# Two-layer graph kernel on one core: the first group's transposes tile by tile, h1's turn one chunk ahead, one copy ahead in row 1

## Chip, cores and metric
One core of a Trainium2 chip. The metric is the device time of one execution in microseconds (us); lower is better. Three runs of the kernel before took 1801.19, 1801.26 and 1804.86 us.

## What is computed
```python
h = relu(layernorm(x))                       # x: 4096 x 512
node_att = softmax(h @ node_w, axis=0)
e = (h @ edge_w) @ (h @ edge_w).T            # 4096 x 4096
e = where(adj > 0, e, -9e15)
combined = node_att * softmax(e, axis=1)
x = x + (adj * combined) @ (h @ weight) + bias
h1 = relu(layernorm(x))
x = x + relu((adj @ h1) @ weight1)
```

## The kernel before
The order of the work is written out by hand. Each engine has its own instruction stream and they meet in semaphores: TensorE (PE), VectorE (DVE), ScalarE (ACT), GpSimd (POOL), and SyncE (SP), which issues all the DMAs in one queue, in its program's order. 4096 rows are 32 row tiles of 128 (`TILES`), 4096 columns are 8 chunks of 512 (`CHUNKS`). Every product is made of three f16 products of a high and a low part: ScalarE makes the high part of a value (`*_hi`), VectorE subtracts it from the value and so makes the low part (`*_lo`).

**Groups (to about 180 us).** 4 row tiles make a group; there are 8 groups. VectorE gathers layernorm's statistics (`bn_stats`, `gather_variances`), GpSimd makes the rough 1/sqrt (`rough`, L605), VectorE refines it (`newton_step`, L869 to L876) and writes the 4 tiles of `h` (`normalise`, L899). In group 0 TensorE transposes `h` through the PSUM tensor `banks` (`transpose_h`, L1247), in 4 banks, one for each 128 of the 512 columns (k); ScalarE (`hT_hi`, L636) and VectorE (`hT_lo`, L911) make its parts, and TensorE multiplies (`project`, L1241). `edge_lo(k)` makes the low part of a quarter of `edge_w` on VectorE, from `stage_edge` (in the trace `s_lo`) and the high part, in `shared`. L864 is the helper `lo_of` that serves `edge_lo`, `gT_lo`, `p_lo` and others.

**Stages (about 180 to 1365 us).** Stage i works on row tile i. TensorE makes the scores of the chunks c >= i // 4 (`make_scores`, L1241), and sends their transposes out for the rows below (`raw_of` on ScalarE, L695; `transpose_scores` on TensorE, L1247; `copy_scoresT` on ScalarE, L703; `store_scoresT` on SP, L474). The chunks c < i // 4 come from there (`load_scores`, L430). VectorE masks (`mask_scores`, L1040) and takes the row's maximum (`neg_max`, L1135), ScalarE makes the exponential (`exp_part`, L687), VectorE multiplies by adj (`times_adj`, L1049). `p_hi_of` (ACT, L727) and `p_lo_of` (DVE) put a chunk's probabilities into a stage buffer, SP transposes it by DMA (`transpose_probs`, L448), and in the next stage TensorE multiplies (`add_products`, L1325). The halves of the adjacency rows are 1 MB loads (`load_adj`, L409), and ScalarE casts them (`cast_adj`, L681). VectorE masks up to 4 chunks of row i + 1 during stage i.

**h1 (a chain beside it, two to three rows behind).** In stage i VectorE starts with `make_x1(i - 2)` (L1102), which needs `x_sb` with the bias added: SP loads it (`next_x`, L412), GpSimd adds (`add_bias`, L614). Then come the statistics, `normalise1`, `h1_hi_of` (ACT, L733), `h1_lo_of` (DVE, L1081) and the DMA transpose `transpose_h1` (SP, L454) into `h1T`. TensorE uses it in `make_y` (L1241), in the following stage between chunks 2 and 3 of `add_products`; `make_y(29)` comes after chunk 1 of the last row's.

p and h1 share the stage buffers (3, from row 24 on 4, from row 28 on 6). `stages()` gives each turn the buffer that was used longest ago; a turn waits for the DMA transpose of the one that had it (`stage_free`). `H1_AFTER` says after which chunk h1 has its turn, in this table, on SP and on VectorE:

```python
                for c in range(CHUNKS):
                    transpose_probs(i, c)
                    ...
                    if c == H1_AFTER and i >= 2:
                        transpose_h1(i - 2)
                    ...
                    if i + 1 < TILES and c < (i + 1) // SUPER:
                        load_scores(i + 1, c)
                    ...
                    if c == 4 and i >= 2:
                        next_x(i - 1)
```

**Last part (1365 us to the end).** TensorE multiplies adj by y (L1375), row tile by row tile.

Of the kernel before, what the change touches and what calls it, by code (L numbers as in the profile page):

```python
# [7 lines left out]
P = 128  # L8
N, D = 4096, 512
TILES = N // P  # L10
KD = D // P
# [103 lines left out]

PASSED = 2

H1_AFTER = 5

@functools.lru_cache(None)
# [35 lines left out]
def wait_from(engine, semaphore, value):  # L157

    if isinstance(value, int) and value <= 0:
        return  # L160
    engine.wait_ge(semaphore, value)

def build_program(nc, x, adj, weight, bias, node_w, edge_w, weight1, out):
# [12 lines left out]
    with ExitStack() as ctx:  # L177
# [446 lines left out]
        def _(act):  # L624
# [50 lines left out]
            def cast_adj(i, q):  # L675

                n = 2 * i + q // 2
                act.wait_ge(ring_in[n % RING], (n // RING + 1) * 16)
                wait_from(act, penalty_made, i * QUARTERS + q - 1)
                wait_from(act, adj_16_out[q % 2], min(2 * i + q // 2, 2 * EARLY) * 16)  # L680
                nc.scalar.activation(adj_16[:, q % 2], ring[n % RING][:, q % 2 * QW:(q % 2 + 1) * QW], ACT.Copy).then_inc(adj_16_made, 1)  # L681
# [59 lines left out]
            def step(i):  # L741
# [21 lines left out]
                    copy_scoresT(i, CHUNKS - 2)  # L763
                exp_part(i, 3)
                if i == 0:
                    cast_adj(1, 1)
                p_hi_of(i, 1)
                if 0 < i < TILES - 1:
                    cast_adj(i + 1, 0)
                if i == 0:  # L770
                    raw_of(1, 0)
                p_hi_of(i, 2)
                if i == 0:
                    copy_scoresT(i, CHUNKS - 1)
# [14 lines left out]
                    copy_scoresT(1, 2)  # L789
                if i >= 3:  # L790
                    y_hi_of(i - 3)
                if i == 1:
                    raw_of(2, 0)
                p_hi_of(i, 5)
                if i == 1:
                    raw_of(2, 1)
                    copy_scoresT(2, 0)
                if i >= 2:
                    h1_hi_of(i - 2)
                p_hi_of(i, 6)  # L800
                if i == 1:
                    raw_of(2, 2)
# [58 lines left out]
        def _(dve):  # L861
# [116 lines left out]
            dve.wait_ge(stats_made, GT)  # L978
            gather_variances(0)
            edge_lo(0)  # L980
            normalise(0, 0)
            for k in range(KD):
                hT_lo(0, k, 0)
                if k + 1 < KD:
                    edge_lo(k + 1)
            dve.wait_ge(xg_in[1], 16)
            gather_stats(1, 1)
            project(0, 0, 1, 16)
# [245 lines left out]
        def _(pe):  # L1234
# [15 lines left out]

            def transpose_h(g, k, slot):
                pe.wait_ge(h_made, g * GT + GT)
                if g:
                    wait_from(pe, hT_lo_made, g * KD + k - 1)
                transposed(hT_ps[k % 2] if g else hT0_ps[k], lambda t: hg[slot][:, t, k * P:(k + 1) * P], hT_done)

            def support(j, slot, t):
                wait_from(pe, s_lo_made, j - 1)
# [24 lines left out]
                    support(g * GT + t, slot, t)  # L1283

            pe.wait_ge(ident_made, 2)
            for k in range(KD):
                transpose_h(0, k, 0)
            for g in range(GROUPS - 1):
                project(g, g % 2)
            project(GROUPS - 1, 2, supports=False)  # L1290
# [157 lines left out]
```

## Time and profile before
| | |
|---|---|
| median of three runs | 1801.26 us |
| profiled execution, its time | 1797.18 us |
| its span | 1795.4 us |
| TensorE busy | 1767.3 us (98%) |
| VectorE busy | 986.6 us (55%) |
| ScalarE busy | 722.7 us (40%) |
| GpSimd busy | 70.7 us (4%) |
| SP's DMA queue, share of 16 engines | 79.9% |
| granted TensorE clock, mean | 0.999 |

The span is the part of the execution that the trace covers, from the first to the last instruction. A row of the timeline has the start in us from the span's start, the length, engine, line, operation, out<-in, shapes, count, and in brackets the idle time of the engine before it and what ended it. PEld is TensorE's weight load, SPq an issue in SP's queue. The length of an issue is SP's own time; it grows when the queue is full. Instructions of an engine overlap a little at their ends: a row of 0.69 us is followed by the next after 0.60 us.

### The profile page before, as it was taken

How to read it: one execution, taken by the hardware profiler on the slowest of the kernel's cores; microseconds unless marked ns; L12 is line 12 of the kernel's file. 1: busy time of each engine (PE TensorE's matmuls, PEld its weight loads, DVE VectorE, ACT ScalarE, POOL GpSimd, SP SyncE). 2: the span in 40 equal slices, each digit the busy share in tenths (PEclk: the TensorE clock that was granted, in tenths of full speed). 3: DMA queues.
4: the chain of work that ended last, by engine and by line, in shares of the span. 5: the costliest groups of instructions: out<-in, count | busy, mean ns of one | idle time of the engine just before them, and what ended most of it. 6: DMA issues, size and time to landing. Idle time of an engine off the chain costs nothing.

```text
span 1795.4 us, 23426 instructions
## 1 busy us (share of the span) xinstructions
PE 1767.3 (98%) x8522; PEld 841.3 (47%) x8522; DVE 986.6 (55%) x2106; ACT 722.7 (40%) x1133; POOL 70.7 (4%) x80
## 2 busy tenths in 40 slices
PE   6999999999999999999999999999899999999999
PEld 3444455445544444444444444444344444444444
DVE  7776466566566666766666667776751333330000
ACT  3333555444445554546446454554421222230000
POOL 1000000000000000000000000000000000000000
PEclk9999999999999999999999999999999999999999
DMA  5434299877777789997998999999989999999300
GB/s 199 99 78 111 75 223 223 206 181 187 186 187 186 197 209 214 225 223 194 216 219 198 237 220 221 235 241 223 248 178 270 300 319 319 311 314 223 88 18 24
DMA packets 596316, 360.07 MB, mean 201 GB/s; under 512 B 470768, under 2 KB 535024, under 8 KB 583920
## 3 DMA queue, kind: packets, MB, share of 16 engines
q1 hardware_dynamic: 596208, 358.69, 79.9%
q8 instruction: 60, 0.98, 0.2%
q14 instruction: 48, 0.39, 0.1%
HBM read 161.22 MB, written 82.05 MB: 135 GB/s over the span
## 4 chain that ended last, share of the span: by engine, by line
PE 83%; DVE 6%; issue 4%; ACT 3%; SPq 2%; DMA 2%; POOL 0%; DVEq 0%; ACTq 0%; POOLq 0%
PE banks L1241 29%; PE banks L1325 26%; PE banks L1375 25%; PE banks L1247 3%; ACT probs L687 2%; SPq L448 1%; DMA probs<-scores_scratch 1%; DVE probs L1049 1%; DVE shared L864 1%; DVE probs L1040 1%; DMA x_sb<-in_x 1%; ACT shared L727 0%; DVE shared L1010 0%; DVE scoresT_sb L864 0%; DVE gT_lo L864 0%
## 5 line engine op out<-in xcount | busy, mean ns | idle before, releaser
L1325 PE MATMUL banks<-s_hi,arena 128*128 128x512 f16 x2048 | 627.4, 379 | 0.0
L1325 PE MATMUL banks<-s_lo,arena 128*128 128x512 f16 x1024 | 388.1, 379 | 0.0
L1325 PEld LDWEIGHTS banks<-s_hi,arena 128*128 128x128 f16 x2048 | 200.3, 98 | 233.4 <-issue 0.2
L864 DVE SCALAR_TENSOR_TENSOR shared<-probs,shared 128x512 f16<-128x512 f32 x236 | 163.9, 698 | 92.9 <-ACT shared L727 92.8
L1241 PE MATMUL banks<-gT_hi,gT_lo 128*128 128x512 f16 (+1 forms) x576 | 209.7, 366 | 0.0
L1241 PE MATMUL banks<-gT_lo,gT_hi 128*128 128x512 f16 (+1 forms) x576 | 209.7, 366 | 0.0
L1241 PE MATMUL banks<-gT_hi 128*128 128x512 f16 (+1 forms) x576 | 209.4, 366 | 0.0
L1049 DVE TENSOR_TENSOR probs<-probs,arena 128x512 f32<-128x512 f32 x256 | 175.8, 687 | 42.2 <-ACT probs L687 41.8
L727 ACT ACTIVATE shared<-probs 128x512 f16<-128x512 f32 x236 | 145.4, 628 | 124.8 <-DMA arena<-shared 109.6
L1375 PE MATMUL banks<-gT_hi,arena 128*128 128x512 f16 x512 | 194.0, 379 | 0.0
L1375 PE MATMUL banks<-gT_lo,arena 128*128 128x512 f16 x512 | 194.0, 379 | 0.0
L1375 PE MATMUL banks<-gT_hi,s_hi 128*128 128x512 f16 x512 | 194.0, 379 | 0.0
L1375 PE MATMUL banks<-gT_lo,s_hi 128*128 128x512 f16 x512 | 194.0, 379 | 0.0
L687 ACT ACTIVATE probs<-probs,neg_max 128x512 f32<-128x512 f32 (+2 forms) x128 | 145.7, 1143 | 62.4 <-DVE neg_max L1135 62.4
L1040 DVE CUSTOM_DVE_ANT_0 probs<-banks,shared 128x512 f32<-128x512 f32 (+3 forms) x144 | 93.8, 656 | 111.3 <-PE banks L1241 107.2
L1197 DVE TENSOR_REDUCE odd_half<-s_lo 128x1 f32<-128x2048 uint16 x32 | 73.2, 2286 | 148.4 <-DMA s_lo<-in_adj 148.4
L1325 PEld LDWEIGHTS banks<-s_lo,arena 128*128 128x128 f16 x1024 | 100.2, 98 | 113.2
L695 ACT ACTIVATE shared<-banks 128x512 f32<-128x512 f32 (+2 forms) x130 | 73.3, 564 | 192.3 <-PE banks L1247 156.7
L681 ACT ACTIVATE shared<-arena 128x1024 bf16<-128x1024 f32 x128 | 133.9, 1047 | 25.9 <-DMA adj_scratch<-shared 17.5
L830 ACT ACTIVATE shared<-s_lo 128x2048 bf16<-128x2048 f32 x32 | 61.1, 1911 | 166.9 <-DMA s_lo<-in_adj 166.9
L1205 DVE TENSOR_TENSOR s_lo<-s_lo,probs 128x512 f32<-128x512 f32 x32 | 22.1, 692 | 181.9 <-ACT s_lo L837 169.9
L1241 PE MATMUL banks<-w_hl,h1T 128*128 128x512 f16 x384 | 89.8, 384 | 6.4 <-DMA h1T<-shared 6.3
(99 smaller groups left out, 1660.6 us busy)
## 6 DMA issues: line engine op xcount, KB each, us to landing
arena<-in_adj SPq DMA_DIRECT2D x64, 1024.0 KB, 6.3
s_lo<-in_adj SPq DMA_DIRECT2D x32, 1024.0 KB, 9.6
scores_scratch<-scoresT_sb SPq DMA_DIRECT2D x112, 256.0 KB, 2.7
probs<-scores_scratch SPq DMA_DIRECT2D x112, 256.0 KB, 3.6
adj_scratch<-shared SPq DMA_DIRECT2D x64, 256.0 KB, 5.7
adj_scratch<-shared SPq DMA_DIRECT2D x32, 512.0 KB, 5.0
x_sb<-in_x SPq DMA_DIRECT2D x32, 256.0 KB, 3.4
x_scratch<-x_sb SPq DMA_DIRECT2D x32, 256.0 KB, 5.9
```

Of the source, the lines that this page charges most:

```text
L681: nc.scalar.activation(adj_16[:, q % 2], ring[n % RING][:, q % 2 * QW:(q % 2 + 1) * QW], ACT.Copy).then_inc(adj_16_made, 1)
L687: nc.scalar.activation(piece, piece, ACT.Exp, bias=neg_max[:, :], scale=1.0 / E_SCALE, accum_out=chunk_sum[:, i % 2, g:g + 1]).then_inc(ex ...
L695: nc.scalar.activation(raw[:, a:CW], score_ps[computed(i, c) % SCORE_BANKS][:, a:CW], ACT.Copy).then_inc(raw_made, 1)
L727: nc.scalar.activation(stage[slot][:, 0], probs[:, c * CW:(c + 1) * CW], ACT.Copy, scale=P_SCALE).then_inc(pT_hi_made, 1)
L830: nc.scalar.activation(late_16[:, n % 2], late_adj[n % 2], ACT.Copy).then_inc(late_16_made, 1)
L864: nc.vector.scalar_tensor_tensor(out=to, in0=src, scalar=scale, in1=hi, op0=ALU.mult, op1=ALU.subtract).then_inc(made, 1)
L1040: nc.vector.tensor_tensor_reduce(piece[:, a:CW], piece if c < R else score_ps[computed(i, c) % SCORE_BANKS][:, a:CW], penalty[:, c // 2 % ...
L1049: nc.vector.tensor_tensor(piece, piece, ring[n % RING][:, c % 4 * CW:(c % 4 + 1) * CW], ALU.mult).then_inc(probs_made, 1)
L1197: nc.vector.tensor_reduce(out=odd_half[:, k:k + 1], in_=late_adj[n % 2].bitcast(mybir.dt.uint16)[:, 0:2 * HALF:2], axis=AX.X, op=ALU.max). ...
L1241: last = nc.tensor.matmul(bank, stationary(a, k), moving(b, k), start=(k == 0 and n == 0), stop=(k == KD - 1 and n == 2))
L1325: last = nc.tensor.matmul(att_ps[i % 2], pT[:, c, h, b, :], s[:, j, :], start=(j == 0 and m == 0), stop=(j == TILES - 1 and m == 2))
L1375: last = nc.tensor.matmul(banks[:, slot * GT + t, :], adjT_grp[slot][t][:, j * P:(j + 1) * P], y[:, place(j), :], start=(j == 0 and m == 0 ...
```

## The change
Five edits. `H1_AFTER` becomes 4, so in the table of buffers, on SP and on VectorE h1's turn comes after chunk 4 and not after chunk 5. On ScalarE `h1_hi_of` goes ahead of `p_hi_of(i, 5)` by hand. `raw_of(1, 0)` goes ahead of `cast_adj(1, 1)` and `p_hi_of(0, 1)`. On VectorE `edge_lo(1)` goes ahead of `normalise(0, 0)`, and `edge_lo(2)` and `edge_lo(3)` between it and the first `hT_lo`. On TensorE the transposes of group 0 are ordered by tile (t) and not by bank (k), each tile waiting for its own `h_made`; a bank's `hT_done` comes with its last tile.

```diff
-H1_AFTER = 5
+H1_AFTER = 4
...
                 if i == 0:
+                    raw_of(1, 0)
                     cast_adj(1, 1)
                 p_hi_of(i, 1)
                 if 0 < i < TILES - 1:
                     cast_adj(i + 1, 0)
-                if i == 0:
-                    raw_of(1, 0)
                 p_hi_of(i, 2)
...
                 if i >= 3:
                     y_hi_of(i - 3)
+                if i >= 2:
+                    h1_hi_of(i - 2)
                 if i == 1:
                     raw_of(2, 0)
                 p_hi_of(i, 5)
...
-                if i >= 2:
-                    h1_hi_of(i - 2)
                 p_hi_of(i, 6)
...
             gather_variances(0)
             edge_lo(0)
+            edge_lo(1)
             normalise(0, 0)
+            edge_lo(2)
+            edge_lo(3)
             for k in range(KD):
                 hT_lo(0, k, 0)
-                if k + 1 < KD:
-                    edge_lo(k + 1)
...
             pe.wait_ge(ident_made, 2)
-            for k in range(KD):
-                transpose_h(0, k, 0)
+            for t in range(GT):
+                pe.wait_ge(h_made, t + 1)
+                for k in range(KD):
+                    last = nc.tensor.transpose(hT0_ps[k][:, t * P:(t + 1) * P], hg[0][:, t, k * P:(k + 1) * P], ident[:, :])
+                    if t == GT - 1:
+                        last.then_inc(hT_done, 1)
```

VectorE's first instructions, before (`shared<-s_lo,shared` is `edge_lo`, `probs<-banks,probs` is `hT_lo`):

```order
L977 BN_STATS stats<-arena 128x6 x4
L889 BN_AGGR moments<-stats 128x2 x4
L892 TENSOR_SCALAR var_eps<-moments 128x4
L864 SCALAR_TENSOR_TENSOR shared<-s_lo,shared 128x512
L869 TENSOR_TENSOR newton<-rough 128x4
L871 TENSOR_TENSOR newton<-newton,var_eps 128x4
L873 TENSOR_SCALAR newton<-newton 128x4
L876 TENSOR_TENSOR rstd<-newton,rough 128x4
L899 TENSOR_SCALAR arena<-arena,moments,rstd 128x512 x4
L911 SCALAR_TENSOR_TENSOR probs<-banks,probs 128x512
L864 SCALAR_TENSOR_TENSOR shared<-s_lo,shared 128x512
L911 SCALAR_TENSOR_TENSOR probs<-banks,probs 128x512
```

And now (the lines of this part are one lower):

```order
L976 BN_STATS stats<-arena 128x6 x4
L888 BN_AGGR moments<-stats 128x2 x4
L891 TENSOR_SCALAR var_eps<-moments 128x4
L863 SCALAR_TENSOR_TENSOR shared<-s_lo,shared 128x512 x2
L868 TENSOR_TENSOR newton<-rough 128x4
L870 TENSOR_TENSOR newton<-newton,var_eps 128x4
L872 TENSOR_SCALAR newton<-newton 128x4
L875 TENSOR_TENSOR rstd<-newton,rough 128x4
L898 TENSOR_SCALAR arena<-arena,moments,rstd 128x512 x4
L863 SCALAR_TENSOR_TENSOR shared<-s_lo,shared 128x512 x2
L910 SCALAR_TENSOR_TENSOR probs<-banks,probs 128x512 x4
```

Two `edge_lo` stand ahead of the Newton step, two ahead of the first `hT_lo`, and the four `hT_lo` stand in a row.

SP's queue in a late stage (i = 26), from the issue of `transpose_probs(26, 4)` on, before (L474 is a store of transposed scores, L430 `load_scores`, L412 `next_x`, L454 `transpose_h1`):

```order
L448 DMA_TRANSPOSE arena<-shared 128x8x128
L474 DMA scores_scratch<-scoresT_sb 128x4x128
L430 DMA probs<-scores_scratch 128x512
L412 DMA x_sb<-in_x 128x512
L448 DMA_TRANSPOSE arena<-shared 128x8x128
L454 DMA_TRANSPOSE h1T<-scoresT_sb 128x8x128
L430 DMA probs<-scores_scratch 128x512
L448 DMA_TRANSPOSE arena<-shared 128x8x128
```

And now:

```order
L448 DMA_TRANSPOSE arena<-shared 128x8x128
L474 DMA scores_scratch<-scoresT_sb 128x4x128
L454 DMA_TRANSPOSE h1T<-shared 128x8x128
L430 DMA probs<-scores_scratch 128x512
L412 DMA x_sb<-in_x 128x512
L448 DMA_TRANSPOSE arena<-scoresT_sb 128x8x128
L430 DMA probs<-scores_scratch 128x512
L448 DMA_TRANSPOSE arena<-shared 128x8x128
```

h1's transpose has moved ahead of three issues: the load of the scores' chunk 4, the load of `x_sb` and the transpose of chunk 5.

## Rows read from the trace of the kernel before

**Rows 1.** Waits of TensorE: us in total, times, longest us
```profile
PE banks L1241 <- DMA h1T<-shared: 6.3, 3, 3.0
PE banks L1247 <- ACT shared L695: 2.4, 1, 2.4
```

**Rows 2.** Timeline of all engines, 7 to 21 us
```profile
7.96 0.69 DVE L864 SCALAR_TENSOR_TENSOR shared<-s_lo,shared 128x512 f16<-128x512 f32 x1
8.04 1.50 POOL L605 TENSOR_TENSOR rough<-var_eps,half 128x4 f32<-128x4 f32 x1 [6.36 <-DVE var_eps L892]
...
10.37 1.91 DVE L899 TENSOR_SCALAR arena<-arena,moments,rstd 128x512 f32<-128x512 f32 x4
...
12.43 3.58 PE L1247 MATMUL banks<-ident,arena 128*128 128x128 f32 x16 [12.43 <-DVE arena L899]
...
14.18 0.69 DVE L911 SCALAR_TENSOR_TENSOR probs<-banks,probs 128x512 f16<-128x512 f32 x1 [1.90 <-ACT probs L636]
...
18.38 2.46 DVE L884 BATCH_NORM_STATS2 stats<-arena 128x6 f32<-128x512 f32 x4
```

**Rows 3.** The same timeline, GpSimd's second and third rough
```profile
21.84 2.29 DVE L864 SCALAR_TENSOR_TENSOR arena<-s_hi,arena 128x2048 f16<-128x2048 f32 x1
...
22.01 2.99 POOL L605 TENSOR_TENSOR rough<-var_eps,half 128x4 f32<-128x4 f32 x1 [12.47 <-DVE var_eps L892]
...
35.89 1.01 POOL L605 TENSOR_TENSOR rough<-var_eps,half 128x4 f32<-128x4 f32 x1 [10.89 <-DVE var_eps L892]
```

**Rows 4.** Timeline of ScalarE and TensorE, 220 to 231 us
```profile
220.05 1.05 ACT L681 ACTIVATE shared<-arena 128x1024 bf16<-128x1024 f32 x1
...
221.51 0.37 ACT L695 ACTIVATE shared<-banks 128x256 f32<-128x256 f32 x1
...
229.24 0.60 ACT L703 ACTIVATE scoresT_sb<-banks 128x512 f32<-128x512 f32 x1 [3.12 <-DMA scores_scratch<-scoresT_sb]
...
230.25 0.59 ACT L695 ACTIVATE shared<-banks 128x512 f32<-128x512 f32 x1
...
230.89 0.66 PE L1247 MATMUL banks<-ident,shared 128*128 128x128 f32 x4
```

**Rows 5.** Waits of VectorE from 850 to 1070 us, those for TensorE
```profile
DVE probs L1040 <- PE banks L1241: 9.7, 8, 2.1
```

**Rows 6.** Waits of VectorE from 1100 to 1310 us, those of make_x1
```profile
DVE x_sb L1102 <- POOL x_sb L614: 9.4, 4, 2.5
...
DVE x_sb L1102 <- issue: 6.0, 3, 2.2
```

**Rows 7.** Timeline of SP and VectorE in stage 26, around the load of x
```profile
1179.30 0.39 SPq L412 DMA_DIRECT2D x_sb<-in_x  x1
...
1181.12 1.64 SPq L454 DMA_TRANSPOSE h1T<-scoresT_sb  x1
...
1184.42 0.75 DVE L1102 SCALAR_TENSOR_TENSOR x_sb<-banks,row_fac,x_sb 128x512 f32<-128x512 f32 x1 [2.45 <-POOL x_sb L614]
```

**Rows 8.** Timeline of the last stages; the last row: windows, granted clock, DMA share, GB/s
```profile
1218.46 0.69 DVE L1040 CUSTOM_DVE_ANT_0 probs<-probs,shared 128x512 f32<-128x512 f32 x1 [1.45 <-DMA probs<-scores_scratch]
...
1291.94 4.02 SPq L448 DMA_TRANSPOSE arena<-shared  x1
...
1302.05 4.45 PE L1241 MATMUL banks<-w_hl,h1T 128*128 128x512 f16 x12 [2.95 <-DMA h1T<-shared]
...
1305.35 0.69 DVE L1040 CUSTOM_DVE_ANT_0 probs<-probs,shared 128x512 f32<-128x512 f32 x1 [0.97 <-DMA probs<-scores_scratch]
...
1318.65 1.29 SPq L448 DMA_TRANSPOSE arena<-scoresT_sb  x1
...
1321.99 1.28 SPq L454 DMA_TRANSPOSE h1T<-shared  x1
...
1325.36 2.76 PE L1241 MATMUL banks<-w_hl,h1T 128*128 128x512 f16 x12 [0.73 <-DMA h1T<-shared]
...
1302.05:1306.04 3.99, 3.99 (x11) 1.52 (x12) 2.88 (x10) 0.00 (x0) 0.00 (x0) 0.57 1.15 268
```

More of the change, by code:

```diff
@@ L1252, in transpose_h @@
                 pe.wait_ge(h_made, g * GT + GT)
-                if g:
-                    wait_from(pe, hT_lo_made, g * KD + k - 1)
-                transposed(hT_ps[k % 2] if g else hT0_ps[k], lambda t: hg[slot][:, t, k * P:(k + 1) * P], hT_done)
+                pe.wait_ge(hT_lo_made, g * KD + k - 1)
+                transposed(hT_ps[k % 2], lambda t: hg[slot][:, t, k * P:(k + 1) * P], hT_done)
             def support(j, slot, t):
```

## The prediction
> **What bounds the kernel now.** I read the waits of TensorE first. TensorE is busy for 98% of the span and no other engine for more than 55%, so only its idle stretches can shorten the kernel. It sits idle 12.43 us before its first instruction [rows 2], and in [rows 1] 2.4 us for ScalarE's copy `raw` (L695) and 6.3 us, in three waits, for `h1T`, the transposed input of a `make_y`. Those are the three places that the change touches. What each wait is worth depends on what stands behind it, so I next read the timeline around each.
>
> **Start, the work now.** In [rows 2] VectorE (DVE) makes the group's four `h` tiles in 1.91 us from 10.37. TensorE begins at 12.43, when the last is there, and needs 3.58 us for 16 transposes, which is 0.21 us each. VectorE reads the first result at 14.18. From there to 18.38 it works without a break: four `hT_lo` and three `edge_lo`, seven of 0.60 us.
>
> **Start, the change.** The 16 transposes become 4 per tile, and the first can run from about 10.9. At 0.21 us each they take longer than the tiles (1.91 us for four), so TensorE paces itself: 16 are done at 10.9 + 3.4 = 14.3. But a bank's `hT_done` now comes with the last tile. The first bank is complete after 13 transposes, at 10.9 + 13 x 0.21 + 0.2 = 13.9, where ScalarE began at about 13.5 before. So `hT_lo` begins at 14.6 instead of 14.2, but then four of 0.60 us follow with no `edge_lo` between, and VectorE is free at 17.0 instead of 18.4: **-1.4 us**, if everything ahead is as it was.
>
> It is not. `edge_lo(1)` is put into VectorE's wait for `rough`, which GpSimd (POOL) makes. In [rows 2] that instruction took 1.50 us and ended 0.89 us after `edge_lo(0)`. In [rows 3] the same instruction took 2.99 us beside a 2.29 us `lo_of` on `w_hl`, again ending 0.9 us after it, and 1.01 us in a later group, where VectorE's inputs came from a bank. I read this as GpSimd standing still while VectorE reads two inputs from SBUF. A second such instruction then either holds GpSimd for another 0.6 us or is itself held behind it. Either way `newton_step` starts 0.6 to 0.7 us later, and with it the tiles and everything above. Taken: -1.4 + 0.7 = **-0.7 us**. Bounds: -1.4, if GpSimd loses nothing, and +1.0, which is -0.7 plus the 1.7 us that twelve matmuls lose at the lower clock (below), if TensorE's clock rises later than here. The later `edge_lo` (2, 3) go into VectorE's wait between 12.3 and 14.2 and cost nothing. If that cover were gone they would cost 1.2 us.
>
> The Trainium skill, in "SBUF — State Buffer", section "Who interferes with whom", says that a VectorE instruction with two SBUF inputs contends with a GpSimd instruction that reads SBUF, and that whoever is first blocks the other. That speaks against this placement. By that rule the term is -0.7, without it -1.4. The durations above agree with it.
>
> **The raw copy.** TensorE's wait of 2.4 us [rows 1] ended when `raw_of(1, 0)` was made, at 221.51 + 0.37 [rows 4]. The copy now stands ahead of `cast_adj` and `p_hi(1)`, so it runs at 220.05, where `cast_adj` ran, and TensorE goes on 1.46 us earlier. What is late next? Three chunks on, TensorE's transpose at 230.89 starts 0.05 us after `raw_of(1, 3)` is made (230.25 + 0.59). It has no slack. That copy stood behind `copy_scoresT(1, 1)`, which had waited 3.12 us for a store's landing. SyncE (SP) issues that store behind a transpose of chunk 2, which waits for `p_lo(2)`. And `p_lo(1)`, with all behind it on VectorE, comes up to 0.37 us later, since `p_hi(1)` now has the copy, which takes that long, ahead of it. So TensorE's head start is used up at 230.9 and 0.3 us is lost: **+0.3 us**, bounds -1.5 (the gain stays) and +0.5.
>
> **h1 one chunk ahead.** The `make_y` of the last stages wait for `h1T`: TensorE's work from one to the next (22.6 us from 1302.05 to where the last wait began, [rows 8]) is shorter than the stage of the other engines. Beyond stage 24 nothing on VectorE waits for TensorE any more: [rows 5] has 9.7 us of such waits from 850 to 1070 and [rows 6] is what it waits for after 1100. So from there TensorE follows, and only the **last** `h1T` before the end of the stages counts: `make_y(29)` at 1325.36, issued at 1321.99. Waits ahead of it are filled up again. `h1T` is now issued behind chunk 4's transpose, at 1318.65 + 1.29 + 0.05 = 1320.0: **-2.0 us**, bounds -2.8 and -1.3 (two steps of SyncE, or one).
>
> The price is paid on SyncE's queue. In each stage `next_x`, the load of `x_sb`, stood ahead of `h1T` [rows 7]; now `h1T` stands ahead of it, and of `load_scores(4)`. GpSimd adds the bias when `x_sb` lands, and VectorE's `make_x1` waits for that, with the next row's masks behind it. In [rows 6] that wait is 9.4 us in four plus 6.0 us in three, some 2.2 us each, in seven stages running; in [rows 7] VectorE idles 2.45 us at 1184.42. So where nothing later waits longer, each stage grows by what the load is put back. By transfer that is 0.26 MB (eight 128 x 128 f16 blocks) at 268 GB/s [rows 8], or 1.0 us; by SyncE's issue it is 1.3 us, a transpose at 1318.65, to 1.64 us, `h1T` in [rows 7]. I take 1.1, since the DMA share there is over 1 and transfers queue. It counts fully in three stages, in which VectorE runs from `make_x1` to `neg_max` without another wait. In the four after that a wait for `load_scores(6)` follows, 1.45 us in the first and 0.97 in the last [rows 8], and hides it but for 0.1. Sum 3 x 1.1 + 0.1 = **+3.4 us**. Bounds: 0, if something else holds `make_x1` as long, and 3 x 1.7 + 3 x 0.3 + 0.7 = +6.7.
>
> In the stages before the 24th I cost the move at nothing: VectorE waits for TensorE there [rows 5], up to 2.1 us at a time, and this covers 1.1. If that cover were gone, each such stage would cost TensorE nothing at once, but bring forward the stage from which it follows.
>
> **Sum.** -0.7 + 0.3 - 2.0 + 3.4 = **+1.0 us**. The profiled execution took 1797.18 us (span 1795.4), so it would be 1798.2. The median of the three runs is 4.1 us above that execution, and on it the forecast is 1802.3 us. About 0.2%, 3.6 us, is what a measurement of this kernel can tell from no change (its own runs spread by that).
>
> **Rivals.**
> - *The load of x was not what held VectorE.* Then the 3.4 falls away and the sum is -2.4: 1798.9 us. For it: other transfers land around the same time. Against: the releaser named in [rows 7] is the bias addition. Chance 0.20.
> - *All three gains stand.* -1.4 - 1.5 - 2.0 = -4.9: 1796.4 us. It needs GpSimd untouched and a store that lands earlier. Chance 0.07.
> - *The lower clock in the last wait.* In [rows 8], after the 2.95 us wait that ended at 1302.05, twelve matmuls took 4.45 us where twelve take 2.76, and the granted clock of that stretch was 0.57 on the mean, so mostly at the 1.2 GHz level. It cost 1.7 us, but the next wait hid it. By my sum the last wait grows from 0.73 to about 3 us and nothing hides it there: +2.7, 1804.0 us. The skill's "TensorE: Matmul & The Clock Gate", section "Part 1: The HAM clock gate (the "warmup" mystery)", says that the throttled state is the default and activity releases it; by it this is a matter of luck from run to run. Chance 0.18.
> - *The other side: SyncE's queue costs more.* If `h1T` in its new place blocks SyncE for 1.7 us in each stage, since the queue is full there, the stages grow by 6.7 and the sum is +4.3: 1805.6 us, slower. It decides from 6.0 us on, about 1.6 us per stage. For it: chunk 4's transpose just ahead needed 4.02 us to issue at 1291.94 [rows 8]. Chance 0.15.
>
> **How the numbers follow.** The forecast has 0.40. Faster by over 0.2%: 0.07, and 0.08 of the first rival where start or copy gain too, together 0.15. Slower: 0.15, and 0.05 of the clock's case, together 0.20. Within 0.2%: 0.65. The range runs from 1797.0, between the first two rivals, to 1806.8, the fourth with part of the clock's loss.
>
> **What would show it.** GpSimd's first `rough` (or `edge_lo(1)`) should be 0.6 us longer; if not, the start gains 1.4. TensorE's wait at 219.5 should be about 1 us and a new one should stand near 224 or 231. In the last stages `make_x1` should wait 3.3 us instead of 2.2 and `neg_max` should come 3 us later by row 28. `make_y(29)` should wait 2 to 4 us. A distance from `neg_max` 24 to 31 that has not grown makes the forecast wrong.

## Result, and the profile after

| | before | changed |
|---|---|---|
| median, run alternately (14 runs each) | 1801.74 us | 1805.44 us |
| lowest to highest | 1797.66 to 1805.7 | 1801.88 to 1807.85 |
| ratio, 95% interval | | 1.0023 (1.0014 to 1.0033) |
| profiled execution (its span) | 1797.18 (1795.4) | 1805.31 (1803.5) |

The change makes the kernel slower by about 4.1 us (2.5 to 5.9), just over what can be told from no change. The profiled executions are 8.1 us apart, because that of before was 4.6 us below its median and that of the change at its own. A second profile of before took 1798.95 us.

The waits of TensorE in the changed kernel, which answer to [rows 1] (us in total, times, longest):

```profile
PE banks L1241 <- DMA h1T<-scoresT_sb: 6.4, 2, 3.6
PE banks L1247 <- ACT shared L695: 4.9, 7, 1.6
PE banks L1241 <- DMA h1T<-shared: 1.9, 2, 1.7
```

The waits for `h1T` were meant to shrink and have grown from 6.3 to 8.3 us: TensorE waits more at the end because VectorE, which it follows there, has become slower.

**Start.** The same timeline as [rows 2]:

```profile
7.96 1.02 POOL L605 TENSOR_TENSOR rough<-var_eps,half 128x4 f32<-128x4 f32 x1 [6.28 <-DVE var_eps L891]
8.50 1.37 DVE L863 SCALAR_TENSOR_TENSOR shared<-s_lo,shared 128x512 f16<-128x512 f32 x2 [0.62 <-ACT shared L627]
9.79 0.15 DVE L868 TENSOR_TENSOR newton<-rough 128x4 f32<-128x4 f32 x1
...
10.58 1.92 DVE L898 TENSOR_SCALAR arena<-arena,moments,rstd 128x512 f32<-128x512 f32 x4
...
11.27 3.65 PE L1288 MATMUL banks<-ident,arena 128*128 128x128 f32 x16 [11.27 <-DVE arena L898]
...
14.94 2.48 DVE L910 SCALAR_TENSOR_TENSOR probs<-banks,probs 128x512 f16<-128x512 f32 x4 [1.25 <-ACT probs L636]
...
17.34 2.46 DVE L883 BATCH_NORM_STATS2 stats<-arena 128x6 f32<-128x512 f32 x4
```

TensorE begins 1.16 us earlier, and VectorE's next group at 17.34 instead of 18.38, 1.04 us earlier. GpSimd's `rough` took 1.02 us and not 1.50: here it began before VectorE, which waited for ScalarE until 8.50. The Newton step is 0.22 us later, although `rough` was 0.48 us shorter: now the second quarter stands ahead of it.

**Raw copy.** TensorE and ScalarE at chunk 3 of row 1, [rows 4] after the change:

```profile
229.47 0.59 ACT L695 ACTIVATE shared<-banks 128x512 f32<-128x512 f32 x1
...
230.12 0.66 PE L1247 MATMUL banks<-ident,shared 128*128 128x128 f32 x4 [0.87 <-ACT shared L695]
```

The transpose that started at 230.89 starts at 230.12, 0.77 us earlier, where the start had given 1.04 or 1.05. The copy's head start of 1.46 us is gone by here, in new waits, and against this one profile of before it even loses 0.3 us. But the second profile of before, which has the copy in its old place, waits at the same transpose too:

```profile
232.22 0.66 PE L1247 MATMUL banks<-ident,shared 128*128 128x128 f32 x4 [0.92 <-ACT shared L695]
```

From `neg_max` of row 0 to this transpose it is 18.00 us in the first profile of before, 19.04 in the second, 18.28 in the change and 19.24 with the raw copy alone. So neither the +0.3 us nor the wait of 0.87 us can be put down to the copy.

**Late stages.** VectorE's waits from 1100 to 1310 us, to be read beside [rows 6]:

```profile
DVE x_sb L1102 <- POOL x_sb L614: 13.6, 4, 4.1
DVE probs L1040 <- DMA probs<-scores_scratch: 11.9, 9, 2.7
...
DVE x_sb L1102 <- issue: 7.3, 2, 3.7
...
DVE x_sb L1102 <- PE banks L1328: 3.9, 1, 3.9
```

`make_x1` waits 24.8 us in seven stages, where it waited 15.4. The window is the same, the stages are not quite: over the seven stages in which before waits, the change waits 26.6 us. The row behind SyncE's part of it is stage 26 again ([rows 7]):

```profile
1182.26 3.27 SPq L448 DMA_TRANSPOSE arena<-shared  x1
1185.57 0.58 SPq L474 DMA_DIRECT2D scores_scratch<-scoresT_sb  x1
1186.25 1.28 SPq L454 DMA_TRANSPOSE h1T<-shared  x1
...
1187.58 0.57 SPq L430 DMA_DIRECT2D probs<-scores_scratch  x1
1188.25 0.39 SPq L412 DMA_DIRECT2D x_sb<-in_x  x1
...
1193.54 0.75 DVE L1102 SCALAR_TENSOR_TENSOR x_sb<-banks,row_fac,x_sb 128x512 f32<-128x512 f32 x1 [4.06 <-POOL x_sb L614]
```

From the end of chunk 4's transpose to the issue of `x_sb` it is 2.72 us, where it was 1.27; h1's transpose is 1.28 us. VectorE idles 4.06 us instead of 2.45.

And the last wait, with the windows' row of the stretch behind it (us, busy times, then granted clock, DMA share, GB/s), against [rows 8]:

```profile
1328.67 1.29 SPq L454 DMA_TRANSPOSE h1T<-scoresT_sb  x1
...
1331.81 4.45 PE L1241 MATMUL banks<-w_hl,h1T 128*128 128x512 f16 x12 [3.58 <-DMA h1T<-scoresT_sb]
```

```profile
1332.63:1336.05 3.42, 3.42 (x9) 1.22 (x8) 0.75 (x1) 0.00 (x0) 1.26 (x1) 0.50 1.09 221
```

TensorE was idle for 3.58 us, and then its granted clock was at the 1.2 GHz level for 3.42 us. The twelve matmuls took 4.45 us instead of 2.76, and nothing after them waits: 1.7 us are lost.

To see where the chain stretches I use the starts of `neg_max` (L1135, one for each row) and of `make_y(29)`. The first column is the start of `neg_max` of row 0 from the span's start, the others are distances, all in us:

| profile | row 0 | rows 0 to 3 | 3 to 21 | 21 to 31 | row 31 to make_y(29) |
|---|---|---|---|---|---|
| before | 212.89 | 111.36 | 683.73 | 298.91 | 18.47 |
| before, second profile | 213.18 | 112.89 | 683.74 | 298.91 | 18.41 |
| changed | 211.84 | 113.65 | 683.87 | 306.18 | 16.27 |

The two profiles of before agree in the last three columns to 0.1 us. That is closer than such profiles mostly are: in the experiments below, kernels with h1 and `x_sb` in their old places took 297.33, 298.90 and 300.68 us from row 21 to 31. So the change's profile loses 7.3 us between rows 21 and 31, of which some 2 us either way may be variation, and gains 2.2 at the last `h1T`. Row by row, against the first profile, the 7.3 is +1.3 and +1.5 (rows 22, 23), +0.2 (24), +0.9, +2.1 and +1.7 (25 to 27), and -0.5 in all for 28 to 31.

### The profile page after: what moved, and what is told of

Read it like the earlier page. It is cut to its first block, busy times and chain, and to the rows that moved or that the text cites. A ratio compares the mean times of both kernels' runs of the same rounds, so it can differ in the third digit from the quotient of the medians.

```text
span 1803.5 us, 23426 instructions
## 1 busy us (share of the span) xinstructions
PE 1770.5 (98%) x8522; PEld 841.4 (47%) x8522; DVE 996.6 (55%) x2106; ACT 721.1 (40%) x1133; POOL 72.9 (4%) x80
## 4 chain that ended last, share of the span: by engine, by line
PE 78%; DVE 7%; issue 4%; DMA 4%; ACT 3%; SPq 3%; POOL 1%; DVEq 0%; ACTq 0%; POOLq 0%
PE banks L1241 27%; PE banks L1378 25%; PE banks L1328 24%; PE banks L1247 3%; ACT probs L687 2%; DVE shared L863 1%; DMA x_sb<-in_x 1%; SPq L448 1%; DVE probs L1049 1%; DVE probs L1040 1%; DMA arena<-shared 1%; SPq L454 1%; DVE shared L1010 1%; ACT shared L727 1%; DVE scoresT_sb L863 1%
## 5 line engine op out<-in xcount | busy, mean ns | idle before, releaser
L863 DVE SCALAR_TENSOR_TENSOR shared<-probs,shared 128x512 f16<-128x512 f32 x238 | 173.7, 733 | 145.7 <-ACT shared L727 145.6
L681 ACT ACTIVATE shared<-arena 128x1024 bf16<-128x1024 f32 x128 | 133.8, 1046 | 34.8 <-DMA adj_scratch<-shared 29.9
```

The lines of the kernel that those rows point to most:

```text
L863: nc.vector.scalar_tensor_tensor(out=to, in0=src, scalar=scale, in1=hi, op0=ALU.mult, op1=ALU.subtract).then_inc(made, 1)
```

## Experiments

Each kernel ran alternately with before on one chip, in five rounds, the second profile of before apart. The chip was not the same for all of them, so each time is set against before's beside it. "Change" is the kernel as changed.

### The three parts alone

The h1 part (H1_AFTER and ScalarE's order):

```diff
-H1_AFTER = 5
+H1_AFTER = 4
...
+                if i >= 2:
+                    h1_hi_of(i - 2)
                 if i == 1:
                     raw_of(2, 0)
                 p_hi_of(i, 5)
```

> The kernel before with h1's turn one chunk ahead alone (table, SP, VectorE, ScalarE). Theory (the load of x_sb behind h1's transpose lengthens each late stage by 1.5 to 2 us, and stage 3 by over 1 us): slower than before by 4 to 6 us, more than the whole change, which also has the start's gain of 1 us; make_x1 waits 3.6 to 4 us in stages 25 to 31 where it waited 1.9 to 2.5; neg_max of row 31 comes 7 to 9 us later. Rival (the change's loss is from start or raw copy, or from a clock that happens to fall): within 1 us of before.

Measured: 1808.89 us (1802.15 to 1813.9, 6 runs), ratio 1.0052 (1.0032 to 1.0071), +9.4 us (5.8 to 12.8), more than the 4 to 6 expected. The whole loss and more lies in this part. Its profiled execution, 1803.15 us, was near its fastest. Its chain from row 21 to 31 took 302.89 us, 4.0 more than before's, and from row 31 to `make_y(29)` 16.25. VectorE's waits in it:

```profile
DVE x_sb L1102 <- POOL x_sb L614: 16.5, 5, 3.8
...
DVE x_sb L1102 <- issue: 7.2, 2, 3.6
```

So the same wait has grown as in the change, to 23.7 us. In the rows from 21 to 31 it shows as 4.0 us in this profile and as 7.3 in the change's. The profile is 5.7 us below this kernel's own median, and what the slower executions lose beyond it was not profiled.

The start part:

```diff
             edge_lo(0)
+            edge_lo(1)
             normalise(0, 0)
+            edge_lo(2)
+            edge_lo(3)
...
-            for k in range(KD):
-                transpose_h(0, k, 0)
+            for t in range(GT):
+                pe.wait_ge(h_made, t + 1)
```

> The kernel before with group 0 transposed tile by tile and edge_lo moved, alone. Theory: TensorE's first product ends 1 us earlier and everything behind keeps that: 1 us faster than before (0.5 to 1.4). Rival (TensorE's clock rises later because its early work has gaps): no gain or up to 1.7 us slower, with matmuls 0.43 us apart in the first product.

Measured: 1798.64 us, ratio 0.9992 (0.9982 to 1.0002), -1.4 us. `neg_max` of row 0 stood at 211.72.

The raw copy alone:

```diff
                 if i == 0:
+                    raw_of(1, 0)
                     cast_adj(1, 1)
                 p_hi_of(i, 1)
```

> The kernel before with raw_of(1, 0) ahead of cast_adj(1, 1) and p_hi_of(0, 1), alone. Theory: the wait of 2.4 us near 219 shrinks to 1.0, and 0.3 us is lost in the end at TensorE's transpose near 231, which waits for raw_of(1, 3): within 0.5 us of before, neg_max of row 1 some 0.3 us later. Rival (the gain stays): 1.4 us faster.

Measured: 1798.35 us, ratio 0.9991 (0.9979 to 1.0002), -1.6 us. Neither small part can be told from no change. The three sum to +6.4 us, and the whole change measured +4.1; with their intervals these agree.

### The load of x ahead of h1's transpose

```diff
+                    if c == 4 and i >= 2:
+                        next_x(i - 1)
                     if c == H1_AFTER and i >= 2:
                         transpose_h1(i - 2)
...
-                    if c == 4 and i >= 2:
-                        next_x(i - 1)
```

> The whole change, but with next_x issued ahead of transpose_h1 (and of load_scores(4)) in SP's queue. Theory: the late stages are as long as before or 0.3 us shorter, make_x1 waits 2.3 us or less there, h1T stays 2 us ahead in its stage, so make_y(29) starts 2 to 3 us earlier than before: 2 to 4 us faster than before, 6 to 8 faster than the change. Rival (what lengthens the stages is h1's transpose ahead of the scores' load, or ScalarE's and VectorE's order, not the load of x): as slow as the change, within 1 us.

Measured: 1794.81 us (1792.89 to 1796.19), ratio 0.9971 (0.9959 to 0.9983): 5.2 us faster than before (3.1 to 7.4), beyond the 2 to 4 expected, with h1's transpose still one chunk ahead. From row 21 to 31 it took 296.25 us. VectorE's waits from 1100 to 1310, and SyncE's queue in stage 26:

```profile
DVE probs L1040 <- DMA probs<-scores_scratch: 23.1, 18, 3.5
...
DVE x_sb L1102 <- POOL x_sb L614: 5.5, 4, 1.4
...
DVE x_sb L1102 <- issue: 3.7, 3, 1.2
```

```profile
1178.54 0.58 SPq L474 DMA_DIRECT2D scores_scratch<-scoresT_sb  x1
1179.21 0.45 SPq L412 DMA_DIRECT2D x_sb<-in_x  x1
1179.76 1.24 SPq L454 DMA_TRANSPOSE h1T<-shared  x1
...
1183.78 0.75 DVE L1102 SCALAR_TENSOR_TENSOR x_sb<-banks,row_fac,x_sb 128x512 f32<-128x512 f32 x1 [1.36 <-POOL x_sb L614]
```

With one issue moved past two others `make_x1` waits 1.36 us in that stage, not 4.06. What the change loses is the place of this load. Of the 15.6 us that `make_x1` no longer waits between 1100 and 1310 us, 11.2 are waited for the scores instead (23.1 us against 11.9). Here `x_sb` stands ahead of the scores of chunk 4 too, where the kernel before has it behind them; what that alone gives was not run.

### h1's transpose behind the load of x

Chunk 4 in the order scores, `x_sb`, h1's transpose:

```diff
-                    if c == H1_AFTER and i >= 2:
-                        transpose_h1(i - 2)
...
                     if c == 4 and i >= 2:
                         next_x(i - 1)
+                    if c == H1_AFTER and i >= 2:
+                        transpose_h1(i - 2)
```

> The whole change, with chunk 4's order on SyncE's queue as scores, x_sb, h1's transpose: x_sb stands again where the kernel before has it (right behind the scores of chunk 4), and h1's transpose is still one chunk earlier than before, now the last of the chunk. Theory (what the change pays is only that h1's transpose, 1.3 us of the queue, stands ahead of the scores of chunk 4 and of x_sb): the chain from neg_max of row 21 to row 31 is within 1.5 us of before's 298.9, and with h1T's landing still 1 to 2 us earlier against the chain and the start's 0.6 to 1 us the time is 1794 to 1798, that is 2 to 5 us below the change as made paired with before at about 1798. Rival (any transpose that is issued a chunk earlier shortens the room of the queue for T5 and the scores of chunk 5, whatever stands ahead): the chain stays 5 us or more longer than before's, and the time is 1801 to 1806.

Measured: 1797.52 us, ratio 0.9986 (0.9975 to 0.9997), -2.5 us. The chain from row 21 to 31 took 301.57 us, 2.7 above before's: outside the 1.5 expected and far from the rival's 5. From row 31 to `make_y(29)` it was 17.34, so 1.1 of the 2.2 us stay gained. The loss of the change is gone with h1's transpose still a chunk early. The 2.7 us are little more than the 1.8 by which the start part alone, with no h1 moved, stands above before. So it is the order of three issues within chunk 4 that decides, and the earlier turn alone costs little. Which of the two loads behind h1's transpose, `x_sb` or the scores of chunk 4, costs how much is not separated by this run, which puts both back; the one above moved `x_sb` alone.

### The load of x one chunk later, in the kernel before

```diff
-                    if c == 4 and i >= 2:
+                    if c == 5 and i >= 2:
                         next_x(i - 1)
```

> The kernel before with x_sb issued one chunk later, after h1's transpose of chunk 5, and nothing else changed. Theory (what the change costs in the late stages is the place of x_sb's load, not h1's earlier turn itself): make_x1's waits grow by 2 us and more in each of the last ten stages, and the time is slower than before by 8 to 25 us, with no h1 moved. Rival (the earlier turn of h1's transpose delays something else, adj or PE's own order): x_sb has slack, and the time is slower by under 3 us.

Measured: 1834.73 us, ratio 1.0191 (1.0176 to 1.0205), +34 us, more than either theory gave. Rows 21 to 31 took 325.70 us. VectorE waits 32.6 us in six stages for `make_x1`:

```profile
DVE x_sb L1102 <- POOL x_sb L614: 21.1, 4, 6.4
...
DVE x_sb L1102 <- PE banks L1325: 5.8, 1, 5.8
DVE x_sb L1102 <- issue: 5.7, 1, 5.7
```

Nothing of h1 was moved here, so a late `x_sb` by itself stretches the stages. I had expected at most 25 us; rows 21 to 31 grew by 2.7 us each, and row 3 already stood 48.6 us behind row 2 (42.6 in the kernel before).

### The load of x two chunks earlier

```diff
+                    if c == 2 and i >= 2:
+                        next_x(i - 1)
                     if c == 2 and 2 * i + 3 < 2 * TILES:
                         load_adj(2 * i + 3)
```

> The whole change, with the load of x_sb issued two chunks earlier (after the scores of chunk 2, ahead of adj's 1 MB and of everything of chunks 3 and 4) in each late stage. Theory (x_sb's landing holds VectorE's make_x1, and with it each late stage): VectorE no longer waits at make_x1 in any stage, the chain of neg_max grows by no more than in the experiment with x first at chunk 4 (1794.8), and likely by 0.5 to 1 us less in each of the last five stages that still waited there; h1T's landing then is what PE waits for at the end, and the time is 1789 to 1794. Rival (the load moved ahead only shifts the queue's delay to adj and the scores): the loads of adj or scores land late, PE or VectorE wait for those instead, and the time is 1794 to 1800.

> The kernel before with that move alone: x_sb issued after the scores of chunk 2. Theory: make_x1's waits of 1.4 to 2.5 us in the last eight stages go, and the time falls by 2 to 8 us against the kernel before (1792 to 1798). Rival (another wait ends at the same time, the scores' landing or the turn of p_tile): those waits only change their name, and the time is within 1 us of before.

Measured: in the change 1797.33 us, ratio 0.9994 (0.9985 to 1.0002); in the kernel before 1801.14 us, ratio 1.0009 (1.0000 to 1.0018), which is +1.6 us. Both rivals won in kind; the second had said within 1 us of before, and the interval includes that. From 1100 to 1310 us `make_x1` waits nowhere any more, and VectorE waits for the loads of the scores instead, first in the change and then in the kernel before with this move. Before as it is waits 18.7 us for them, in 12 times:

```profile
DVE probs L1040 <- DMA probs<-scores_scratch: 33.5, 23, 3.8
```

```profile
DVE probs L1040 <- DMA probs<-scores_scratch: 28.3, 19, 3.0
```

All these loads share one queue. The changed kernel's windows, late in the stages, show how full it is (busy times of PE, PEld, DVE, ACT and POOL, granted clock, DMA share, GB/s):

```profile
1130.00:1200.00 70.00, 69.92 (x328) 31.86 (x326) 47.74 (x119) 31.62 (x53) 4.90 (x5) 1.00 1.00 224
1200.00:1260.00 60.00, 58.23 (x271) 26.53 (x272) 43.07 (x106) 29.61 (x47) 3.63 (x4) 1.00 1.01 231
```

With a share of 1.00 I read these runs so that a transfer put ahead delays one behind it. VectorE needs both the scores and `x_sb`. Each one put too early is paid by the other; the place between the store and h1's transpose is the best of those tried.

### Half of adj later

The 1 MB load ahead of chunk 3 seemed the one that nobody waits for: in stage 26 of the changed kernel the second transpose behind it takes SyncE 3.27 us instead of 1.24.

```diff
-                    if c == 2 and 2 * i + 3 < 2 * TILES:
-                        load_adj(2 * i + 3)
...
+                    if c == 5 and 2 * i + 3 < 2 * TILES:
+                        load_adj(2 * i + 3)
```

> The whole change, with the load of adj's second half (1 MB, of row i + 1) issued at chunk 5, behind x_sb's load, instead of at chunk 2; x_sb stays behind h1's transpose. Why: in each late stage SyncE's queue holds the transpose after that 1 MB load for 2.2 to 5.0 us instead of 1.24, and everything behind it (the scores of chunk 4, h1, x_sb) is late by as much. Theory (the loads on the stage's chain of transfers stand in line behind bytes that nobody needs yet): T5's transpose takes under 2 us, x_sb lands 2 to 4 us earlier, make_x1's waits of 3.6 to 4.1 us shrink to 1 to 2 us, and the time is 1790 to 1797 (8 to 15 us below the change as made). Rival (the DMA engines' share is 0.99 to 1.01 from 1060 us on, so it is the sum of the bytes that bounds a stage, wherever a load stands): the delay only moves to the loads behind chunk 5, and the time is 1801 to 1808.

> The whole change with both moves: x_sb's load first at chunk 4 (as in the run at 1794.8) and adj's 1 MB at chunk 5. Theory: no wait at make_x1 and shorter waits for the scores of the last chunks, stages 26 to 30 fall from 29.0 to 27 or 28 us each, and the time is 1786 to 1793. Rival (bytes bound the stage): within 1 us of 1794.8.

Measured: 1948.39 us (ratio 1.0833) and 1915.9 us (1.0678). Neither theory had this. ScalarE's waits from 400 to 1400 us, in the first of the two and then in the change:

```profile
ACT shared L681 <- DMA arena<-in_adj: 247.9, 25, 13.1
```

```profile
ACT shared L681 <- DMA arena<-in_adj: 4.9, 3, 1.9
```

`cast_adj` (L681) turns this half into bf16 in the same stage, and stands on ScalarE ahead of the high part of the running row's last chunk. In 25 waits ScalarE stands still for some 10 us each. I had taken the load's due time from the row that uses it in its masks, and overlooked the cast. The question of whether the stages are bound by the sum of the bytes stays open with this.

### Edge's second quarter later

```diff
             edge_lo(0)
-            edge_lo(1)
             normalise(0, 0)
+            edge_lo(1)
             edge_lo(2)
             edge_lo(3)
```

> The start's part of the change, with edge's low quarter 1 formed after the first group is normalised instead of within it. Theory (in the change VectorE's low quarter 1 stands beside GpSimd's rough and costs VectorE or GpSimd a few tenths of a us when they meet on the port): the first group is normalised 0 to 0.7 us earlier than in the start-only kernel, but edge's low quarters end later by the 0.68 us of one; the first row's neg_max stands within 0.5 us of 211.7, and the time within 1 us of 1798.6. Rival (the low quarter 1 fills an idle spot of VectorE, so moving it costs its whole 0.68 us): neg_max of row 0 is 0.7 us later, and half or more of the start's gain is gone.

Measured: 1797.59 us, ratio 0.9992 (0.9984 to 1.0001), the same as the start part alone. In the profile TensorE began at 10.86, 0.30 us earlier than in the start part alone, and yet `neg_max` of row 0 stood at 212.69, 0.97 us later and outside the 0.5 expected. The rival would have had such a delay from the quarter's place. But TensorE's rate differs too, which another three profiles show. Here is TensorE from 11 to 24 us in the kernel with h1 behind x, and then in the start part alone:

```profile
11.14 3.65 PE L1288 MATMUL banks<-ident,arena 128*128 128x128 f32 x16 [11.14 <-DVE arena L898]
15.56 8.81 PE L1241 MATMUL banks<-probs,shared 128*128 128x512 f16 x30 [0.78 <-DVE probs L910]
```

```profile
11.16 3.39 PE L1290 MATMUL banks<-ident,arena 128*128 128x128 f32 x16 [11.16 <-DVE arena L899]
15.58 8.65 PE L1242 MATMUL banks<-probs,shared 128*128 128x512 f16 x38 [1.03 <-DVE probs L911]
```

Begun within 0.02 us of each other, one does 30 products in the time in which the other does 38. The kernel with h1 behind x, in two windows of equal length (busy times of PE, PEld, DVE, ACT and POOL, granted clock, DMA share, GB/s):

```profile
15.56:19.87 4.31, 4.30 (x11) 1.52 (x12) 4.12 (x7) 2.48 (x3) 0.00 (x0) 1.00 1.05 385
19.87:24.20 4.33, 4.33 (x21) 1.95 (x20) 3.01 (x7) 1.19 (x2) 1.78 (x1) 1.00 0.27 101
```

Of the eight profiles with the start part, four have this stretch (row 0 at 213.27, 213.30, 212.69 and 212.92) and four don't (211.84, 211.72, 211.33 and 211.99). The six without the start part have row 0 at 212.22 to 213.28; two of them show it for a shorter stretch. On the mean of eight against six the start part gives 0.4 us. What the quarter's place costs can't be told beside this.

### A second profile of before

> The kernel before as it is, for a second profile of it, on the question of stage 3. Theory (the 1.2 to 1.6 us that stage 3 is longer in the profile of the change, by VectorE's gT_lo or low quarter of probs beside GpSimd's add of the bias, is a variation between executions: kernels with the change's start or raw copy alone, and with the change's h1 left where it was, show it too): neg_max of row 3 stands 43.2 to 44.6 us behind that of row 2, not 42.58 as in the first profile. Rival (stage 3 is longer because the change moved what runs in it): it stands at 42.4 to 42.8 again, and PE has no wait near 308 us.

Measured: 1798.95 us. Row 3 stands 43.28 us behind row 2, against 42.58 in the first profile and 44.19 in the change's, and TensorE has a wait of 0.53 us at 309.7. VectorE's two low parts at that place in the changed kernel, beside GpSimd's addition, and in the second profile of before:

```profile
306.37 2.35 DVE L863 SCALAR_TENSOR_TENSOR shared<-probs,shared 128x512 f16<-128x512 f32 x2
...
306.62 1.56 POOL L614 TENSOR_TENSOR x_sb<-x_sb,bias_sb 128x512 f32<-128x512 f32 x1 [16.90 <-DMA x_sb<-in_x]
```

```profile
306.89 1.27 POOL L614 TENSOR_TENSOR x_sb<-x_sb,bias_sb 128x512 f32<-128x512 f32 x1 [15.46 <-DMA x_sb<-in_x]
...
307.88 1.43 DVE L864 SCALAR_TENSOR_TENSOR shared<-probs,shared 128x512 f16<-128x512 f32 x2
```

Rows 0 to 3 took 111.0 to 113.9 us in the five profiles with h1 ahead and 111.4 to 114.4 in six without it (those with `x_sb` or adj a chunk or more later left aside), so no difference. So the 1.6 us by which row 3 stands further behind row 2 in the change's profile than in the first of before are most likely variation between executions. The theory holds, though by little: its range began at 43.2, and one profile at 43.28 doesn't exclude that the change adds a part. The collision itself does come with the order: a low part of 0.69 us that takes about 1.75 us is there ten times, in stages from 3 on, in each of the two profiles with h1's transpose ahead of `x_sb`, and at most twice in each of the others, those with adj later left aside. Between rows 3 and 21, where nine of the ten stand, it costs the change nothing (683.87 us against 683.73).

## Why the prediction was right in places and wrong in size

The forecast was +1.0 us and "within 0.2%"; it came out at +4.1 us (2.5 to 5.9). The time lies in the range. The number is that of the rival given 0.15, SyncE's queue costs more than priced, +4.3, and so is the direction; that the two numbers are so close is partly luck. The rival had 1.7 us of issue for `h1T` in each late stage. It was 1.28 in stage 26, and 2.8 of the change's 7.3 us stand in rows which the rival too had at nothing.

- **Start, -0.7.** 1.05 us earlier in this profile, 0.4 on the mean of eight against six. The 0.7 charged for `edge_lo(1)` depends on who is first. Where VectorE was first, `rough` took 1.48 and 1.55 us with both quarters beside it, as long as the 1.50 and 1.55 with one, and from the first quarter to the Newton step it was 1.61 us with one quarter and with two: the second cost nothing. Where GpSimd was first, as in the change, `rough` took 1.02 us and the second quarter itself stood in the way: the Newton step began 1.29 us after the first quarter in the change and 0.62 after it in the kernel before with `x_sb` two chunks earlier, which has one quarter there (1.02 with the raw copy alone). So it costs up to 0.7, on VectorE and not on GpSimd. The prediction's 13.9 us for the first bank adds up to 13.8. That the bound of +1.0 allowed for the clock was right, and it should have had a chance of its own.
- **GpSimd and the port.** By the Trainium skill's page "SBUF — State Buffer", section "Who interferes with whom", whoever is first on the shared port blocks the other. The rows of stage 3 agree in kind: 2.35 us for two low parts and 1.56 for the addition, where they take 1.28 and 1.27 apart. My own step from it, that a second VectorE instruction adds its whole length whoever is first, was wrong where VectorE was.
- **Raw copy, +0.3.** That the head start of 1.46 us is not kept was right. The +0.27 or +0.28 against the first profile of before is no proof of the term: the second has the wait foretold at chunk 3 without the copy, and is itself 1.04 us later there.
- **h1T, -2.0.** Right: 18.47 and 18.41 us became 16.27, and 16.25 with the h1 part alone.
- **Longer stages, +3.4.** The mechanism was right: `x_sb` behind h1's transpose, seen in both directions by moving that one load. This is the step that was mis-sized, at 7.3 us in the change's profile and 4.0 in that of the h1 part alone. First, each of the three free stages cost 1.6 us (rows 25 to 27, 4.7 in all; 3.8 in the h1 part alone) and not 1.1. I had taken the price by transfer, 1.0; nearer to it is SyncE's own issue, 1.28 us and what it displaces, which put the load of `x_sb` back by 1.45 us in stage 26. Second, it did not begin at stage 24. The next bullet has that.
- **Stages before 24, 0.** Wrong. Rows 22 and 23 took 2.8 us more in the change's profile, and 0.7 in that of the h1 part alone, so its size is open. The cover I named was VectorE's wait for TensorE up to 1070 us. It isn't there in the stages whose end sets rows 22 and 23: `make_x1` follows ScalarE's high part without a gap in before, and waits for `x_sb` in the change.

```profile
1037.30 0.75 DVE L1102 SCALAR_TENSOR_TENSOR x_sb<-banks,row_fac,x_sb 128x512 f32<-128x512 f32 x1 [2.31 <-POOL x_sb L614]
...
1068.59 0.75 DVE L1102 SCALAR_TENSOR_TENSOR x_sb<-banks,row_fac,x_sb 128x512 f32<-128x512 f32 x1 [2.05 <-POOL x_sb L614]
```

```profile
1033.98 0.69 DVE L864 SCALAR_TENSOR_TENSOR shared<-probs,shared 128x512 f16<-128x512 f32 x1 [2.53 <-ACT shared L727]
1034.59 0.75 DVE L1102 SCALAR_TENSOR_TENSOR x_sb<-banks,row_fac,x_sb 128x512 f32<-128x512 f32 x1
...
1063.40 0.69 DVE L864 SCALAR_TENSOR_TENSOR shared<-probs,shared 128x512 f16<-128x512 f32 x1 [2.21 <-ACT shared L727]
1064.01 0.74 DVE L1102 SCALAR_TENSOR_TENSOR x_sb<-banks,row_fac,x_sb 128x512 f32<-128x512 f32 x1
```

The first fence is of the change, the second of before, where VectorE idled for ScalarE instead, 2.53 and 2.21 us. In the change it idled 0.74 and 0.73 us for ScalarE just ahead of these rows and then 2.31 and 2.05 us for `x_sb`, so more in sum. Up to row 21 the cover held, although `make_x1` waits 1.6 to 2.4 us in each of the four stages from 900 to 1005 us: 683.87 us from row 3 against 683.73.
- **The last four stages, +0.1 in all.** Right in kind: rows 28 to 31 took no longer (-0.5 in all), since the wait for the scores hid it.
- **The lower clock in the last wait.** It came in the change's profile, +1.7 us, as the rival had it, after a wait of 3.58 us. In the kernel with x first a last wait of 2.98 us was followed by it too (twelve matmuls in 4.08 us), and in the h1 part alone a wait of 3.61 us was not (2.76 us). So the length of the wait alone doesn't decide. The Trainium skill's "TensorE: Matmul & The Clock Gate", section "Part 1: The HAM clock gate (the "warmup" mystery)", on which the prediction drew, isn't contradicted: it makes activity and not one wait what holds the clock up.

Between the two profiles the terms are -1.05 + 2.29 (rows 0 to 3) + 0.14 + 7.27 - 2.20 + 1.69 = +8.1 us, all of it. That the medians are only 3.7 to 4.1 apart is the other side of before's 1797.18 being a low execution. With the stages at 7.3 and nothing else altered the prediction's own sum is +4.9, and with the 4.0 of the h1 part alone +1.6.

What stays open: why executions of the kernel before on one chip differ by up to 9 us, those with h1 ahead alone by 12, and those with adj's half and `x_sb` both moved by 20. The start's clock is 1.3 of it. And what bounds a late stage once neither `x_sb` nor the scores are late was not isolated.

## What to carry to other kernels

When an issue is moved ahead in a full DMA queue, list every load it now precedes and look for the engine that idles on one of them; the price here was a little over the issue's own length (1.6 us for 1.28) in each turn of the loop in which nothing else was waited for. Here the remedy was one line of order: the small load that an engine is idle for goes ahead of the transpose that is not due yet, which turned 4.1 us slower than before into 5.2 us faster. But a stage has several such loads, and moving one far ahead only hands the wait to the next; and before moving a load back, look up everyone who reads it.

A cover found in the profile of before ("VectorE waits for TensorE until 1070 us") can end earlier once the change eats into it. Give the two or three turns at its edge a bound of their own.

One pair of profiles gave 8.1 us where the medians differ by 3.7. Before a difference of about 1 us between two profiles is given to the change, see whether a second profile of before has it too: here the wait that had been foretold for the raw copy was there, and part of stage 3's extra time.

## What the runs showed of the hardware

- A `rough` of 128 x 4 on GpSimd took 1.02 us when it began ahead of VectorE's two-input instruction and 1.48 to 1.55 when it began after it, and which of the two it was varied between profiles of kernels with the same code there.
- A 128 x 512 low part on VectorE took about 1.75 us instead of 0.69 beside GpSimd's addition of 128 x 512 f32, ten times in the change's profile.
- TensorE's clock rose to the 2.4 GHz level early or late from the same start (38 or 30 products in about 8.7 us from 15.6 us on; 0.22 or at first 0.43 us apart). Row 0 stood at 211.7 us on the mean of four profiles with the early rise and at 213.0 on that of four with the late one.
- SyncE's issue of a DMA transpose, under 1.3 us in 181 of 256 cases in the change, was held for 3.27 us in stage 26 with the DMA share near 1.
- One load of 0.25 MB placed one chunk later cost 34 us over the kernel, and a load of 1 MB placed three chunks later 151.
